# Layer 3's soft mixture: lengths by root and reciprocal, fills moved, no barrier before the heads

### Which function is being tuned?

```python
x_unit = _l2norm(xn, axis=-1)           # rows of x
mu_unit = _l2norm(mu, axis=0)           # mu / max(sqrt(sum(mu ** 2)), 1e-12)
logits = jnp.einsum('bnd,des->bnes', x_unit * scale, mu_unit)
dispatch = jax.nn.softmax(logits, axis=1)
combine = jax.nn.softmax(logits.reshape(B, N, E * S), axis=-1).reshape(B, N, E, S)
slot_in = jnp.einsum('bnd,bnes->besd', xn, dispatch)
h = gelu(jnp.einsum('besd,edh->besh', slot_in, w1) + b1[None, :, None, :])
slot_out = jnp.einsum('besh,ehd->besd', h, w2) + b2[None, :, None, :]
out = jnp.einsum('besd,bnes->bnd', slot_out, combine)
...
x = x + s * _silu(out)                  # s: layer 3's attention
```

### Which lines change?

The lengths of `mu` were one GpSimd power of -0.5 on 128 x 256 elements; they become a square root on ScalarE, ahead of its square of the first sequence, and a reciprocal on VectorE, ahead of the product with `mu`. The fills of `own` and `backwards` move from ahead of GpSimd's line to behind its first beta. The barrier between the mixture and the heads goes; in its place TensorE waits until the banks are emptied, and ScalarE waits for the last gate before its first square of the heads.

```diff
@@ -2548,6 +2548,7 @@
             k.m3_filled_by(V, 1, "units", b - 2)
             if b == 0:
                 V.wait_ge(k.m3_length.sem, 1)
+                k.step(V.reciprocal(k.mu_scratch[:, 1, :], k.mu_scratch[:, 1, :]))
                 V.tensor_tensor(k.mu3[:, :], k.mu3[:, :], k.mu_scratch[:, 1, :], ALU.mult).then_inc(*k.m3_mu.up())
             for t in range(TPB):
                 m = k.ts(k.moe[:, j * TPB + t, :], k.lanes_m[j]["xn"][:, t, :], k.m3_rows[j]["ru"][:, t:t + 1])
@@ -2633,6 +2634,9 @@
             j = b % 2
             A.wait_ge(k.m3_xb.sem, b + 1)
             k.after(A, k.m3_ss, b - 1)
+            if b == 0:
+                k.m3_emptied_of(A, 7, "directions")
+                A.activation(k.mu_scratch[:, 1, :], k.mu_scratch[:, 1, :], ACT.Sqrt).then_inc(*k.m3_length.up())
             A.activation(k.normed[:, j * TPB:(j + 1) * TPB, :], k.lanes_m[j]["xn"], ACT.Square).then_inc(*k.m3_sq.up())
 
         def open_copy(b):
@@ -2717,7 +2721,7 @@
         k, G = self, self.G
 
         def done():
-            for count in (k.pool, k.m3_r, k.m3_rr, k.m3_xb, k.m3_ru, k.m3_hm, k.m3_length):
+            for count in (k.pool, k.m3_r, k.m3_rr, k.m3_xb, k.m3_ru, k.m3_hm):
                 k.after(G, count, count.n)
 
         def small(inst, count=None):
@@ -2751,15 +2755,18 @@
             done()
             G.wait_ge(k.m3_xg.sem, b + 1)
             small(G.tensor_tensor(x, x, k.bet[:, :].unsqueeze(1).broadcast_to([P, TPB, D]), ALU.add), k.m3_xb)
+            if b == 0:
+                done()
+                k.fill(k.own[:, :, :], 0.0)
+                for e in range(4):
+                    for c in range(2):
+                        k.fill(k.own[32 * e:32 * e + 32, c, 64 * c + 16 * e:64 * c + 16 * e + 16], 1.0)
+                k.fill(k.backwards[:, :], 0.0)
+                k.keep_where(k.backwards[:, :], ALU.not_equal, 1.0, 1 - P, [[1, P]], 1)
 
         def unit_power(b):
             r = k.m3_rows[b % 2]
             done()
-            if b == 0:
-                m = k.mu_scratch[:, 1, :]
-                k.m3_emptied_of(G, 7, "directions")
-                small(G.tensor_tensor(m, m, k.minus_half[:, 0:1].broadcast_to([P, 256]), ALU.pow), k.m3_length)
-                G.wait_ge(k.m3_length.sem, 1)
             G.wait_ge(k.m3_ss.sem, b + 1)
             k.after(G, k.m3_xu, b - 1)
             small(k.ts(r["ru"], r["ss"], 1e-24, None, ALU.max, eng=G))
@@ -2774,12 +2781,6 @@
             k.m3_emptied_of(G, 6, "hidden", b)
             small(G.tensor_tensor(g, g, k.own[:, :, :].unsqueeze(1).broadcast_to([P, 2, 2, P]), ALU.mult), k.m3_hm)
 
-        k.fill(k.backwards[:, :], 0.0)
-        k.keep_where(k.backwards[:, :], ALU.not_equal, 1.0, 1 - P, [[1, P]], 1)
-        k.fill(k.own[:, :, :], 0.0)
-        for e in range(4):
-            for c in range(2):
-                k.fill(k.own[32 * e:32 * e + 32, c, 64 * c + 16 * e:64 * c + 16 * e + 16], 1.0)
         for s in k.m3_slots():
             if 0 <= s < SEQS:
                 first_power(s)
@@ -3012,6 +3013,8 @@
 
         def square(g, i):
             k.after(A, k.h_nnp, g)
+            if g == 0:
+                k.after(A, k.m3_gt, SEQS)
             if i:
                 k.after(A, k.h_pk, g + 1)
                 A.activation(view(k.squares[:, 2 * S - 1:2 * S], [[-1, S]]), k.bank(3),
@@ -3149,7 +3152,8 @@
         k.m3_dve()
         k.m3_act()
         k.m3_pool()
-        k.meet()
+        for bank in (0, 1, 2, 4, 6, 7):
+            k.after(k.T, k.m3_emptied[bank], k.m3_emptied[bank].n)
         k.heads_pe()
         k.heads_dve()
         k.heads_act()
```

### What does the profiler show before the change?

How to read it: one execution, slowest core, us unless ns; L and a number is a source line. 1 busy time by engine, 2 the same in 40 slices (tenths; PEclk the granted TensorE clock), 3 DMA queues, 4 the chain that set the end, 5 groups by cost and what they waited for, 6 DMA issues and landing times. The chain is left out here.

```text
span 3391.0 us, 57590 instructions
## 1 busy us (share of the span) xinstructions
PE 3122.1 (92%) x20342; PEld 2432.0 (72%) x20342; DVE 2531.4 (75%) x5358; ACT 1701.6 (50%) x3925; POOL 893.4 (26%) x707
## 2 busy tenths in 40 slices
PE   5999998978878799999389999999999999999998
PEld 4767674545454577878267888888888888888887
DVE  4878775867767654555386888888888888888888
ACT  2545543221212244343165666666666666666666
POOL 2101000010100200000552344444444444444443
PEclk9999998989899889899799999999999999999999
DMA  2001101000000000000300000000100000000000
GB/s 52 2 4 51 50 1 47 1 1 0 1 0 1 1 1 1 1 1 1 76 1 1 21 21 9 22 15 20 22 21 21 21 9 21 15 20 21 21 1 26
DMA packets 43552, 53.05 MB, mean 16 GB/s; under 512 B 8645, under 2 KB 27272, under 8 KB 43272
## 3 DMA queue, kind: packets, MB, share of 16 engines
q1 hardware_dynamic: 39298, 47.02, 5.6%
q10 hardware_dynamic: 3974, 2.37, 0.3%
HBM read 38.63 MB, written 10.75 MB: 15 GB/s over the span
## 5 line engine op out<-in xcount | busy, mean ns | idle before, releaser
L75 PE MATMUL banks<-scratch 128*128 128x128 f32 (+3 forms) x3648 | 715.6, 325 | 11.5 <-ACT scratch L2670 8.9
L75 PE MATMUL banks<-nT,w 128*128 128x512 f32 x1184 | 588.3, 616 | 52.4 <-DVE hidden L1562 35.5
L75 PEld LDWEIGHTS banks<-scratch 128*128 128x128 f32 x3648 | 482.9, 192 | 77.0 <-issue 60.2
L75 PEld LDWEIGHTS banks<-scratch,tb 128*128 128x128 f32 x2560 | 356.6, 191 | 102.0 <-issue 61.6
L75 PE MATMUL banks<-scratch,tb 128*128 128x128 f32 x2560 | 368.5, 275 | 0.0
L3116 POOL TENSOR_TENSOR scratch<-scratch,aT 128x1024 f32<-128x1024 f32 x128 | 359.2, 2806 | 4.5 <-DVE aT L2938 4.5
L75 PEld LDWEIGHTS banks<-nT,w 128*128 128x128 f32 x1184 | 205.6, 196 | 213.2 <-issue 146.1
L83 DVE SCALAR_TENSOR_TENSOR scratch<-scratch,tb 128x512 f32<-128x512 f32 (+3 forms) x512 | 340.4, 706 | 8.4
L3108 POOL TENSOR_TENSOR scratch<-backwards,nn 128x512 f32<-128x512 f32 x128 | 133.1, 1040 | 735.9 <-ACT nn L3028 735.9
L83 DVE SCALAR_TENSOR_TENSOR scratch<-tb,nn,banks 128x512 f32<-128x512 f32 (+3 forms) x512 | 267.7, 544 | 76.3 <-PE banks L75 72.1
L2938 DVE TENSOR_TENSOR aT<-banks,turn 64x1024 f32<-64x1024 f32 x256 | 312.8, 1222 | 5.7
(11 more groups left out here) (391 smaller groups left out, 5418.0 us busy)
## 6 DMA issues: line engine op xcount, KB each, us to landing
tb<-head_rows SPq DMA_DIRECT2D x32, 512.0 KB, 7.0
turn<-head_turns SPq DMA_DIRECT2D x64, 128.0 KB, 2.7
head_turns<-loads SPq DMA_DIRECT2D x16, 256.0 KB, 2.8
head_turns<-rotation SPq DMA_DIRECT2D x16, 256.0 KB, 2.9
xs<-in_x SPq DMA_DIRECT2D x8, 256.0 KB
w<-in_L_Wqk SPq DMA_DIRECT2D x16, 128.0 KB, 2.1
out<-xs SPq DMA_DIRECT2D x8, 256.0 KB, 2.3
w<-in_L_w1T SPq DMA_DIRECT2D x1, 1280.0 KB, 9.3
```

The lines of the kernel that those rows point to most:

```text
L75: return self.T.matmul(out, lhsT, rhs, start=start, stop=stop, skip_group_check=True)
```

### How fast was the old version?

| what | before |
|---|---|
| median of 3 runs | 3386.78 us |
| the profiled execution: its time, its span | 3393.24 us, 3391.0 us |
| mean granted TensorE clock | 0.956 |
| TensorE (PE) busy | 3122.1 us, 92% |
| VectorE (DVE) busy | 2531.4 us, 75% |
| ScalarE (ACT) busy | 1701.6 us, 50% |
| GpSimd (POOL) busy | 893.4 us, 26% |

### What was expected?

The prediction took one 41.13 us GpSimd power at the start of layer 3's mixture to bound the kernel where the change acts. Its sum was 3386.8 - 39.6 (power replaced) - 0.2 (barrier) = 3347.0 us, range 3341 to 3352.

### Did it help?

The kernel now needs 1.1% less time.

| what | before | after |
|---|---|---|
| median of 4 runs each | 3388.99 us | 3355.19 us |
| lowest and highest | 3386.07 to 3394.66 us | 3342.29 to 3358.80 us |
| the profiled execution: its time, its span | 3393.24 us, 3391.0 us | 3342.29 us, 3340.9 us |

The ratio of the two means is 0.9891, with a 95% interval of 0.9861 to 0.9921: about 1.1% faster. The median lies 3.2 us above the range that was forecast. The two spans differ by 50 us, more than the change took away, so the traces have to be compared stage by stage.

What follows compares the result with a forecast made beforehand.

Steps and rivals of the forecast that it cites:

- mechanism: At layer 3's mixture start, one 128x256 GpSimd power of 41.13 us lies whole on the path; the change removes it.
- base: Time of the kernel before, from which the forecast gains were subtracted: 3386.8 us.
- The reciprocal: On VectorE just before the product with `mu`: estimated to take 0.5 us.
- The heads behind it: After the mixture: the 1574 us of heads stay as they are.
- The step that the fills come ahead of the row scales at the old place and at the new one: GpSimd's queue at the mixture's start: despite the moved fills, GpSimd should still reach the row scales at about 1655 us.
- the 1 us that the sum allowed for the root: ScalarE, mixture's start: root pass 0.5 us, at worst a 1.28 us table load; row scales start between 1655.0 and 1656.4.
- Leaving out the barrier between the mixture and the heads: At the mixture's end: TensorE still waits for ScalarE's last copy, so this gives about 0.2 us.
- the way from the row scales to VectorE: Mixture's start: row scales and handover to VectorE take 1.9 us, as from the power's end to the product before.
- The rival to the other side: TensorE keeps half speed through the mixture, doubling 104 us of work, ending near 3449 us; chance of slower 0.01.

### Why the prediction missed its range, though its mechanism held

The prediction was 3347.0 us, in a range of 3341 to 3352, from 39.8 us of gain on a base of 3386.8 us; 3355.19 us was measured. What failed is not the mechanism but two things in the sum. Its base, taken as fixed, was 4.4 us too low, and its gain was 2.0 us too high, mostly by a reciprocal put at 0.5 us that took 1.75. The remaining 1.8 of the 8.2 us are put down to the draw of four runs.

**The mechanism was right, and it is the main cause of the outcome.** The prediction said that one power of 128x256 elements, 41.13 us on GpSimd, lay whole on the path at the mixture's start, because nothing else could run until `mu` was divided by its lengths. With the root on ScalarE and the reciprocal on VectorE put in alone, fills and barrier as before, the stretch from the mixture's first instruction to the heads fell from 173.99 to 136.39 us, and the whole change gave 136.20. With all the rest of the change and the power kept it was 175.84, so replacing the power is worth 37.6 us by itself and 39.6 us beside the rest. The heads behind it took 1572.5 us before and after; the prediction had 1574, which cancels in its sum. No part of the gain was lost behind the mixture's start.

**The sum came out 2.0 us short of the 39.8.** The traces give 37.8 us, and three terms were mis-sized:

- The reciprocal was put at 0.5 us, from a product of the same size at 0.42. It took 1.75 us, and the product began 1.79 us after it: 1.3 us more. It runs only after the row scales (GpSimd's powers of the rows' lengths) are ready and so lies on the path whole. That is the order of VectorE's queue and not a need: its input, the root, was ready at 1640.64 us, and VectorE stood idle for 3.20 us ahead of it. An earlier place was not tried. The Trainium skill (VectorE: DVE Perf Modes, "First, the fixed hardware budget") says that the reciprocal is an iterative divide with a repeat count of 8. Here the reciprocal took 1.75 us and the product 0.42, a factor of 4.
- The step that the fills come ahead of the row scales at the old place and at the new one priced their move at nothing, and the sum had the row scales 11.46 us after the mixture's start (1697.98 - 39.6 - 0.5 - 1.9 - 1644.52). They began at 12.07, 0.6 us more. Ahead of the line the fills had partly run while GpSimd had to wait for the first moments anyway; behind the first beta GpSimd works without a pause from the fills to the row scales, and VectorE's sum, which those need, had been ready since 1641.88, 2.4 us before they began. With the new lengths and the fills left in front of the line the row scales began at 10.83, though what that gained was lost again behind the product. With the power kept the move put the product 1.60 us later; of this the 1 us that the sum allowed for the root hid a part. The root itself hardly counted: its table load ran while GpSimd still added beta, so that the square began 0.35 us after the beta's end (1640.54 - 1640.19), against 0.03 us before.
- Leaving out the barrier between the mixture and the heads was to give 0.2 us. It gave none: with it TensorE began the heads 0.32 us after ScalarE's last copy ended (1818.51 - 1818.19), and with the waits in its place 0.32 us after it as well (1768.45 - 1768.13).

Against these, the way from the row scales to VectorE took 1.81 instead of 1.9 us.

**The larger part of the miss was the base and the spread.** The base of 3386.8 us was the median of three runs, one of which was already 8 us higher, and the range was made as if layers 0 to 2 took the same time in each execution. They don't: 39 runs of the kernel before lie between 3383.97 and 3399.50 us, with a median of 3391.21, which is 4.4 us over that base. In six traces the mixture began between 1632.25 and 1645.73 us, and layer 2's 3104 matmuls kept TensorE busy for 442 to 457 us, at granted clocks of 0.93 to 0.90. Layer 2 itself began between 1163.87 and 1169.72. Over the 35 later runs of the kernel before, the shorter ones mostly had the higher mean clock, from a span of 3382.1 us at 0.958 to one of 3397.2 at 0.954. With that base and the gain that the traces show, 3391.2 - 37.8 = 3353.4 us; the eight runs of the change have a median of 3352.62, which is outside the forecast range too. The median of the first four, 3355.19, is a draw from runs between 3342.29 and 3358.80 us. A range of 3341 to 3352 was centred too low by the base and too narrow for a median of so few runs.

**The rival to the other side did not come.** TensorE at half speed through the whole mixture was to end the kernel near 3449 us (3347.0 and 104 us more make 3451); the granted clock of the 120 us behind the product was 0.96 before and after. In both kernels it was 0.50 in the first 5 us of them, with TensorE busy for 3.04 and 3.05 us, and 1.00 from 10 us on.

What stays open is why the granted clock differs between executions of the same code. In the traces of the three kernels with the power layer 2 took 479 us, in the three without it 466 to 473, which looks like a second effect of the change. The other runs speak against it. If the mixture and the heads last in every run what they last in the traces, the mixture's start follows from a run's span (an estimate): between 1635.6 and 1650.7 us in 35 runs of the kernel before, with a median of about 1643, and between 1632.2 and 1648.8 in eight runs of the change, with a median of about 1642. The first traced execution of the change and that of the new lengths alone were each the shortest of their four runs. The medians of all runs differ by 38.6 us where the mixture accounts for 37.8; that leaves 0.8 us, and not the 6 to 13 us that the traces alone would suggest.

### What carries over to other kernels?

A one-time preparation on an engine that is 26% busy can still be the longest wait of a stage: look for a single instruction that lasts as long as an idle stretch of all others, and weigh what has to run behind it on the same queue. When work moves to another place in a queue, ask what the engine waited for at the old place: ahead of the line, where they ran partly inside a wait, the fills held up the beta by 0.8 us; behind the beta, with no wait to fill, they held up GpSimd by 2.4 us. Before a range is given from few runs, look whether some stage's time hangs on the granted clock; here the stage in question repeated in the traces to a hundredth of a microsecond while the median still moved by several.

### What did the runs show of the hardware that was not expected?

- GpSimd's power grows steeply with size: 1.04 us for 128x4 elements, 41.13 us for 128x256. If it grows evenly between these two sizes, that is an estimated 0.16 us for each further column ((41.13 - 1.04) / 252). ScalarE's root of the same tile took 0.42 us, with a table load of 1.28 us ahead of it.
- Layer 2 keeps TensorE busy 95% of the time, and the clock granted to it still fell again and again to the lower of its two levels (1.2 instead of 2.4 GHz). In the kernel before it was 0.50 from 1281 to 1286 us, after 5 us in which TensorE was busy for 3.98, and again from 1541 to 1546, after 5 us in which it was busy for 4.94; from 1311 to 1356 it was 1.00. Over the layer it came to 0.90, 0.92 or 0.93, and the layer to 479, 473 or 466 us. The Trainium skill (TensorE: Matmul & The Clock Gate, "What's actually happening") says that the number of matmuls at the lower clock, counted from a kernel's start, varies between runs of one kernel. Here the like shows in the middle of a kernel: in two executions of the same program layer 2 took 466 and 473 us.
- A gain of 1.25 us just ahead of the mixture's first products was given back within 17 us of the product with `mu`. The windows of the stretch from there to the heads show it, with the lengths alone first:

```profile
1662.00:1773.00 111.00, 96.77 (x620) 81.66 (x620) 85.09 (x216) 82.42 (x186) 46.91 (x69) 0.98 0.03 9
```

```profile
1659.00:1768.00 109.00, 95.21 (x620) 80.72 (x620) 84.37 (x214) 82.17 (x185) 46.86 (x69) 1.00 0.02 6
```

The second is the whole change. The same 620 matmuls were granted 0.98 against 1.00 and kept TensorE busy 1.56 us longer. A second trace of the whole change shows 1.00 as well, but of the lengths alone there is one trace: whether it falls so in every execution was not tried.
